# A macaron block on eight cores: one PSUM ring, packed causal tiles, and a causal layer interleaved with another batch's layer

### Which function is being tuned?

```python
x = L0_attn_x                                  # (16, 512, 128), 16 heads of 8
x = x + 0.5 * f_layer(layernorm(x))            # softmax over queries, no mask
x = x + a_layer(layernorm(x))                  # causal softmax attention
x = x + 0.5 * f_layer(layernorm(x))
x = x + 0.5 * fp4_ffn(layernorm(x))            # stage 2 from here on
x = x + linear_attention_mlp(layernorm(x))
x = x + 0.5 * fp4_ffn(layernorm(x))

def f_layer(x):                                # Wq, Wk, Wv, Wo, Wff
    scores = einsum('bqd,bkd->bkq', q, k) / sqrt(128)
    out = einsum('bkq,bkv->bqv', softmax(scores, axis=-1), v)
    z = l2_normalize(l2_normalize(out @ Wo) @ Wff)
    return gelu(z)

def a_layer(x):
    scores = where(j > i, -inf, (q @ k.T) * 8 ** -0.5)
    return softmax(scores) @ v @ out_proj_w.T + out_proj_b
```

### Which lines change?

The eight PSUM banks are divided anew. One ring of six banks serves every product but the value sums; a step of TensorE's list takes the next bank in order and waits until that bank's last reader is through. One bank each is left for the value sums of the f and the causal layers. The maxima of the causal layer are packed: four heads of the first query tile share a bank, two of the second, and one masking product and one reduction serve a whole bank (11 a group of four heads, before 16). Their exponentials are packed to 512 columns in every slot: key block 0 alone (A), blocks 1 and 3 (B), block 2 of two heads (C), so that 40 slots a layer replace 32, and they go to buffers of their own. The exponentials' buffers of the f layer are two instead of four. The spill and the three loads of stacked rows are now separate steps of SyncE's list. All five lists are new: f:0 and f:1 in full first, then a:0, then a:1 with about half of f:2's slots between its own, then the rest of f:2 and f:3. In the last steps of stage 1 and in stage 2 the steps are as before; one buffer (xq_T1) is allotted in stage 2.

```diff
 W4_LOADS, W4_STEPS, W4_COPIES = 5, 10, 4
...
-RING = 4
-NBUF = 4
-SLOTS = 8
-MIDDLE = NG * SLOTS
-A_WIDTH = (2 * SEQ - P, SEQ - P)
+RING = 6
+NBUF = 2
 A_LOADS = 6
+
+
+MAX_SLOTS = ((0, 0, 4), (1, 0, 2), (1, 2, 2), (2, 0, 1), (2, 1, 1), (2, 2, 1), (2, 3, 1),
+             (3, 0, 1), (3, 1, 1), (3, 2, 1), (3, 3, 1))
+EXP_SLOTS = (("A", 0, 1), ("A", 1, 1), ("A", 2, 1), ("A", 3, 1), ("B", 0, 1), ("B", 1, 1), ("B", 2, 1), ("B", 3, 1),
+             ("C", 0, 2), ("C", 2, 2))
+MAXES, EXPS = len(MAX_SLOTS), len(EXP_SLOTS)
+EXPS_OF = {"A": 4, "B": 8, "C": 10}
+BLOCK_OF = ("A", "B", "C", "B")
+RING_STEPS = ("f_xT", "f_q", "f_k", "f_v", "a_weights", "w4", "f_scores", "wo", "zT", "ff", "a_xT", "a_q", "a_k", "a_v",
+              "a_max", "mT", "a_scores", "uT", "cT", "a_wo", "q_xT")
...
 STAGE1_SP = """
-    f_stack:0 f_stack:1 minus:0 a_stack:0 rows:0.0-1 a_stack:1 rows:0.2-3 rows:1.0-3 f_stack:2 f_stack:3
-    f_stack:0 f_stack:1 minus:0 a_stack:0 rows:0.0-1 a_stack:1 rows:0.2-3 rows:1.0-3 f_stack:2 f_stack:3
+    f_spill:0 f_stack:0.0-2 minus:0 f_spill:1 f_stack:1.0-2 a_spill:0 a_stack:0.0-2 rows:0.0-3 a_spill:1 a_stack:1.0-2
+    rows:1.0 f_spill:2 rows:1.1 f_stack:2.0-2 rows:1.2-3 f_spill:3 f_stack:3.0-2
...
 STAGE1_PE = """
+    f_xT:0 f_q:0 f_k:0 f_v:0 a_weights:0 w4:0.0-2 f_xT:1 f_q:1 f_k:1 f_v:1 f_scores:0.0-14 f_av:0.0 f_scores:0.15-16
...
+    a_av:0.8-10 a_scores:0.36 uT:0.0 a_av:0.11 a_scores:0.37-39 uT:0.1 a_av:0.12 uT:0.2 a_av:0.13-15 a_v:1 uT:0.3 cT:0
+    a_max:1.0-3 a_wo:0 a_max:1.4-13 f_xT:2 a_max:1.14-15 f_q:2 mT:1.0 a_max:1.16 f_k:2 f_v:2 a_max:1.17-26
+    a_scores:1.0 a_max:1.27 mT:1.1 a_scores:1.1 a_max:1.28 a_scores:1.2 a_max:1.29 a_scores:1.3 a_max:1.30
+    a_scores:1.4 a_max:1.31 a_scores:1.5 a_max:1.32 a_scores:1.6 a_max:1.33 a_scores:1.7 a_max:1.34 a_scores:1.8
+    a_max:1.35 a_scores:1.9 mT:1.2 a_scores:1.10 a_max:1.36 a_scores:1.11 a_max:1.37 a_scores:1.12 a_av:1.0-1
+    a_max:1.38-39 a_scores:1.13 a_max:1.40 a_scores:1.14 a_max:1.41 a_scores:1.15-16 f_scores:2.0-3 a_max:1.42
+    f_scores:2.4 a_av:1.2-3 a_scores:1.17 a_max:1.43 f_scores:2.5 a_scores:1.18 f_scores:2.6 a_scores:1.19
+    f_scores:2.7-10 mT:1.3 f_scores:2.11-12 a_av:1.4-5 f_scores:2.13 a_av:1.6 f_scores:2.14 f_av:2.0 f_scores:2.15
+    a_av:1.7 f_av:2.1 a_scores:1.20-27 f_av:2.2 a_scores:1.28-30 f_scores:2.16 a_av:1.8 uT:1.0 a_scores:1.31
+    f_scores:2.17 a_scores:1.32 f_scores:2.18 a_av:1.9-10 a_scores:1.33 f_scores:2.19 a_scores:1.34-35 f_scores:2.20
+    a_av:1.11 f_av:2.3 a_scores:1.36 f_scores:2.21 a_scores:1.37 uT:1.1 f_scores:2.22 a_scores:1.38 f_scores:2.23
+    a_av:1.12 uT:1.2 a_scores:1.39 f_scores:2.24 a_av:1.13 f_scores:2.25-28 a_av:1.14-15 f_scores:2.29-30 f_av:2.4
+    uT:1.3 f_scores:2.31 f_av:2.5 cT:1 f_scores:2.32-36 a_wo:1 f_scores:2.37-42 f_av:2.6-7 f_xT:3 f_scores:2.43-45
+    f_q:3 f_k:3 f_scores:2.46 f_av:2.8 f_scores:2.47 f_av:2.9 f_scores:2.48-56 f_av:2.10-11 f_scores:2.57-63 f_v:3
...
+def ring_banks():
+
+    banks = {}
+    for step in steps(STAGE1_PE):
+        if step[0] in RING_STEPS:
+            banks[step] = len(banks) % RING
+    return banks
+
...
-        ps_ring = ctx.enter_context(nc.psum_tensor("scores_ring", [P, RING, SEQ], F32))
-        bank4, ps_misc, bank6, bank7 = (
-            ctx.enter_context(nc.psum_tensor(name, [P, SEQ], F32)) for name in ("bank4", "misc", "bank6", "bank7"))
-        f_av = (bank6, bank4)
-        f_proj = {"q": ps_misc, "k": bank7}
-        a_av, ps_max = bank4, (bank6, bank7)
+        ps_ring = ctx.enter_context(nc.psum_tensor("ring", [P, RING, SEQ], F32))
+        f_av, a_av = (ctx.enter_context(nc.psum_tensor(name, [P, SEQ], F32)) for name in ("f_av", "a_av"))
+        banks = ring_banks()
+
+        def bank(step, n, i=0):
+            return ps_ring[:, banks[step, n, i], :]
...
+        a_pt = {"A": [sb(f"a_expsA{i}", [P, HG, SEQ]) for i in range(2)],
+                "B": [sb(f"a_expsB{i}", [P, HG, SEQ]) for i in range(2)],
+                "C": [sb("a_expsC", [P, HG, SEQ // 2])]}
...
-            def causal(n, q):
-
-                pool.wait_ge(a_exp_done, 4 * (2 * NG * n + q + 1))
-                step = SEQ if q % 2 == 0 else 2 * P
-                for first in (0, step):
-                    block = pt[q % NBUF][:, :, first:first + P]
+            def causal(n, g, c):
+
+                gi, name = NG * n + g, "ABC"[c]
+                pool.wait_ge(a_exp_done, EXPS * gi + EXPS_OF[name])
+                t = a_pt[name][gi % len(a_pt[name])]
+                for first in ((0,), (0, SEQ - P), (0,))[c]:
+                    block = t[:, :, first:first + P]
                     last = pool.affine_select(out=block, in_=block, compare_op=ALU.is_ge, fill=0.0, base=0,
                                               pattern=[[0, HG], [1, P]], channel_multiplier=-1)
                 last.then_inc(a_causal_done, 1)
...
             def a_exps(n, sl):
 
-                q, j = sl // 4, sl % 4
-                hb = 2 * NG * n + q
-                act.wait_ge(a_sc_pe, 32 * n + sl + 1)
-                if j == 0:
-                    if hb >= NBUF:
-                        act.wait_ge(a_av_pe, hb + 1 - NBUF)
-                    else:
-                        act.wait_ge(f_av_pe, HALVES * NB + hb + 1 - NBUF)
-                width = A_WIDTH[q % 2]
-                act.activation(pt[q % NBUF][:, j, 0:width], a_scores(sl)[:, 0:width], ACT.Exp,
-                               scale=ATT_SCALE).then_inc(a_exp_done, 1)
+                g, (name, first, heads) = sl // EXPS, EXP_SLOTS[sl % EXPS]
+                gi, buffers = NG * n + g, a_pt[name]
+                act.wait_ge(a_sc_pe, NG * EXPS * n + sl + 1)
+                if first == 0 and gi >= len(buffers):
+
+                    before = gi - len(buffers)
+                    act.wait_ge(a_av_pe, NT * before + {"A": 1, "B": 4, "C": 3}[name])
+                if first == 0 and n == 0 and g < 2 and name != "C":
+                    act.wait_ge(w4["turned"], 3)
+                act.activation(buffers[gi % len(buffers)][:, first:first + heads, :].rearrange("p j t -> p (j t)"),
+                               bank("a_scores", n, sl), ACT.Exp, scale=ATT_SCALE).then_inc(a_exp_done, 1)
...
             def a_maxima(n, sl):
-                g, part = sl // SLOTS, sl % SLOTS
-                for i in range(2):
-                    dve.wait_ge(a_max_pe, 64 * n + 2 * sl + i + 1)
-                    if part == 0 and i == 0 and NG * n + g >= 2:
-                        dve.wait_ge(a_mp4, NG * n + g - 1)
-                    t, h = part // 2, 2 * (part % 2) + i
-                    dve.tensor_reduce(a_mx[:, g % 2, t, h:h + 1], ps_max[i][:, 0:(t + 1) * P], AX.X,
-                                      ALU.max).then_inc(a_max_done, 1)
+                g, (t, first, heads) = sl // MAXES, MAX_SLOTS[sl % MAXES]
+                gi, width = NG * n + g, (t + 1) * P
+                dve.wait_ge(a_max_pe, NG * MAXES * n + sl + 1)
+                if sl % MAXES == 0 and gi >= 2:
+                    dve.wait_ge(a_mp4, gi - 1)
+                dve.tensor_reduce(a_mx[:, g % 2, t, first:first + heads],
+                                  bank("a_max", n, sl)[:, 0:heads * width].rearrange("p (h w) -> p h w", w=width), AX.X,
+                                  ALU.max).then_inc(a_max_done, 1)
...
+            def take(step, n, i, semaphore, value):
+
+                at = banks[step, n, i]
+                if at in freed:
+                    pe.wait_ge(*freed[at])
+                freed[at] = (semaphore, value)
+                return ps_ring[:, at, :]
...
             def f_scores(n, r):
...
-                elif 64 * n + r >= RING:
-                    pe.wait_ge(f_exp_done, 64 * n + r + 1 - RING)
                 h = g * HG + j
-                pe.matmul(ps_ring[:, r % RING, :], ks[b][0:MROW, h, kb * P:(kb + 1) * P], qs[b][0:MROW, h, :],
+                dst = take("f_scores", n, r, f_exp_done, 64 * n + r + 1)
+                pe.matmul(dst, ks[b][0:MROW, h, kb * P:(kb + 1) * P], qs[b][0:MROW, h, :],
                           start=True, stop=True).then_inc(f_sc_pe, 1)
...
             def a_maxima(n, sl):
...
-                for i in range(2):
-                    h = g * HG + 2 * (part % 2) + i
-                    if 64 * n + 2 * sl >= 2:
-                        pe.wait_ge(a_max_done, 64 * n + 2 * sl + i - 1)
-                    width = (t + 1) * P
-                    pe.matmul(ps_max[i][:, 0:width], qs[n][0:MROW, h, t * P:(t + 1) * P],
-                              ks[n][0:MROW, h, 0:width], start=True, stop=False)
-                    last = pe.matmul(ps_max[i][:, t * P:width], identb[:, :], mask_qk[:, :], start=False, stop=True)
-                    last.then_inc(a_max_pe, 1)
+                dst, width = take("a_max", n, sl, a_max_done, NG * MAXES * n + sl + 1), (t + 1) * P
+                for k in range(heads):
+                    h = g * HG + first + k
```

(140 more changed lines are left out.)

307 lines of the change are left out of this document (131 added, 176 removed).

### Where does the old version spend its time?

One profiled execution on the slowest core, in us unless ns is written; L12 is line 12 of the kernel. 1 busy time (PEld: TensorE's weight loads), 2 busy tenths in 40 slices (PEclk: granted clock), 3 DMA queues, 4 the chain that ended last, 5 costly groups with the idle time before them and its releaser, 6 DMA issues. The chain is left out here.

```text
span 552.9 us, 6893 instructions; the slowest of 8 cores (538.1 to 552.9 us)
## 1 busy us (share of the span) xinstructions
PE 385.7 (70%) x2063; PEld 164.7 (30%) x2063; DVE 418.2 (76%) x968; ACT 312.4 (57%) x781; POOL 175.6 (32%) x244
## 2 busy tenths in 40 slices
PE   0448798787979559978678787883565818487665
PEld 0222113121434234533222121222244403164344
DVE  6788999997887437671699768978788699835874
ACT  1129999997364235666689868992143623333233
POOL 6300711120123202434011101014445499814552
PEclk9859999897969879999899978996587755678589
DMA  4152055005301610003600460000200000000001
GB/s 112 56 132 59 0 136 101 1 30 136 64 2 59 139 34 3 3 1 106 126 0 2 117 113 0 2 1 0 57 2 0 0 0 1 1 0 2 0 1 38
DMA packets 16142, 22.61 MB, mean 41 GB/s; under 512 B 3271, under 2 KB 13386, under 8 KB 15242
## 3 DMA queue, kind: packets, MB, share of 16 engines
q1 hardware_dynamic: 16106, 22.19, 17.7%
HBM read 16.74 MB, written 5.24 MB: 40 GB/s over the span
## 5 line engine op out<-in xcount | busy, mean ns | idle before, releaser
L585 ACT ACTIVATE exps<-scores_ring,f_negmax 128x512 f32<-128x512 f32 x256 | 172.3, 704 | 23.1 <-DVE f_negmax L773 22.2
L773 DVE TENSOR_REDUCE f_negmax<-scores_ring 128x1 f32<-128x512 f32 x256 | 160.1, 679 | 27.5 <-PE scores_ring L967 26.1
L967 PE MATMUL scores_ring<-qs,ks 125*128 125x512 bf16 x256 | 91.7, 407 | 38.7 <-ACT exps L585 28.9
L859 DVE TENSOR_REDUCE a_mx<-bank 128x1 f32<-128x128 f32 (+3 forms) x128 | 56.7, 485 | 32.4 <-PE bank L1004 31.8
L982 PE MATMUL bank<-exps,f_vs 128*32 128x512 f32 x512 | 70.9, 639 | 0.1
L502 POOL TENSOR_TENSOR f_vs<-f_v,f_inv 128x64 f32<-128x64 f32 x32 | 9.4, 294 | 169.5 <-DVE f_inv L780 169.5
L967 PEld LDWEIGHTS scores_ring<-qs,ks 125*128 125x128 bf16 x256 | 21.7, 98 | 132.9 <-ACT exps L585 109.7
L653 ACT ACTIVATE exps<-scores_ring 128x896 f32<-128x896 f32 (+1 forms) x64 | 42.4, 701 | 32.3 <-PE scores_ring L1027 31.8
L585 ACT ACTIVATION_READ_ACCUMULATOR exps<-scores_ring,f_negmax 128x1 f32 x256 | 56.8, 222 | 0.0
L1002 PE MATMUL bank<-ks,qs 125*128 125x128 bf16 (+3 forms) x128 | 36.5, 324 | 6.2 <-DVE a_mx L859 3.4
L1027 PE MATMUL scores_ring<-qs,ks 128*128 128x512 bf16 (+3 forms) x128 | 28.1, 320 | 15.0 <-DMA qs<-a_mrows 10.8
(11 more groups left out here) (229 smaller groups left out, 708.9 us busy)
## 6 DMA issues: line engine op xcount, KB each, us to landing
ks<-scratch_k SPq DMA_DIRECT2D x36, 96.0 KB
qs<-scratch_q SPq DMA_DIRECT2D x12, 288.0 KB
ks<-scratch_k SPq DMA_DIRECT2D x18, 192.0 KB
qs<-scratch_q SPq DMA_DIRECT2D x6, 576.0 KB
scratch_q<-parts_q SPq DMA_DIRECT2D x6, 384.0 KB, 3.1
scratch_k<-parts_k SPq DMA_DIRECT2D x18, 128.0 KB
x<-in_L_attn_x SPq DMA_DIRECT2D x2, 256.0 KB, 3.8
out<-x SPq DMA_DIRECT2D x2, 256.0 KB, 2.3
```

The costliest lines, as they stand in the source:

```text
L585: act.activation(pt[q % NBUF][:, j, i * SEQ:(i + 1) * SEQ], ps_ring[:, r % RING, :], ACT.Exp, bias=f_negmax[:, r % 16:r % 16 + 1], accum_o ...
L773: dve.tensor_reduce(f_negmax[:, r % 16:r % 16 + 1], ps_ring[:, r % RING, :], AX.X, ALU.max, negate=True).then_inc(f_max_done, 1)
L859: dve.tensor_reduce(a_mx[:, g % 2, t, h:h + 1], ps_max[i][:, 0:(t + 1) * P], AX.X, ALU.max).then_inc(a_max_done, 1)
L967: pe.matmul(ps_ring[:, r % RING, :], ks[b][0:MROW, h, kb * P:(kb + 1) * P], qs[b][0:MROW, h, :], start=True, stop=True).then_inc(f_sc_pe, 1)
```

### How fast was the old version?

| what | value |
|---|---|
| median of 3 runs | 552.23 us |
| the profiled execution | 554.84 us |
| its span on the slowest core | 552.9 us |
| spans of the 8 cores | 538.1 to 552.9 us |
| TensorE busy (matmuls) | 385.7 us (70%) |
| VectorE busy | 418.2 us (76%) |
| ScalarE busy | 312.4 us (57%) |
| GpSimd busy | 175.6 us (32%) |
| granted TensorE clock, slowest core | 0.845 |

### What happened to the run time?

Change in run time: -3.1%.

The changed kernel takes 535.79 us (median of 4 runs, 534.44 to 543.4), the kernel before 553.19 us (median of 4): 17.4 us less, ratio 0.969 with a 95% interval of 0.9653 to 0.9727. In the run of 543.4 us, as in a few runs of the other kernels, one die had a lower granted clock and took longer; such runs are left out of every ratio and of the times of the experiments.

A forecast was written before the change was run, and what follows sets the result against it. ScalarE and VectorE nearly bound f:0 and f:1, TensorE sets the floor from 138 to 374 us; 24 us there plus 3 us in f:0 and f:1 make 27 less, so 525 us, between 508 and 546.

The forecast's parts named there:

- interleaving: Causal stretch: f:2 put between the slots of a:1 fills much of the rest of the idle time; no separate size.
- The step that was too high: 138 to 374 us, TensorE floor near 180 us: at 85% busy the 236 us become about 212, 24 less.
- f:0 and f:1: 38 to 138 us, close to bound by ScalarE and VectorE: two more ring banks win only some 3 us.
- The hole of 11.2 us: Causal stretch: one 11.2 us wait for the DMA of the maxima's rows, behind a:1's stacked rows; new list puts them ahead.
- The packing: 138 to 374 us: removes a few us of fixed cost from VectorE and TensorE, adds a little to ScalarE.
- The way it could have gone wrong: Strict-order ring, two exponential buffers: a:0 takes over half of the old 130 us, interleaving wins nothing, 560 us; slower 0.08.

### Why was the prediction right, and where it was too high?

**Direction, range and cause.** The prediction gave 525 us, between 508 and 546, and 84% for faster. The kernel took 535.8 us: the right way and within the range, with 17.4 us of the 27 that the prediction added up. The main cause of the gain is the one it named: one batch's f layer stands between the steps of the other batch's causal layer. With that interleaving alone taken back, ring and packing kept, the kernel took 552.7 us, against 552.9 us for the kernel before: nothing of the gain was left. With 24 score slots between its own, the second causal layer kept ScalarE busy for 39 of 43 us, alone for 24 of 39. These 24 slots cost 6.4 us there and 21.6 us behind it. The Trainium skill says in Perfetto Trace Analysis, section Optimization Strategy, that where the most contended engine changes from one regime to the next, interleaving the regimes may help. The traces agree: before the change ScalarE was busy for 92.4 of 106 us in the later f layers and for 64 of 130 us in the causal ones.

**The step that was too high.** The prediction took the stretch from 138 to 374 us, where TensorE had 187 us of work, took 7 us of work off it, and filled it to 85%: 24 us. Between like marks, from f:1's last to f:3's last exponential on the slowest cores, it gave 226.1 - 209.6 = 16.5 us. By medians of the eight cores it gave 13.2 us (219.7 to 206.5). On the slowest cores TensorE's busy time fell from 177 to 172 us and its share rose from 78% to 82%. Two parts hold the share down, and neither is reached by the interleaving: f:3, 51 us in which TensorE is busy for 36 and ScalarE, with 48, sets the pace; and 26 us between the two causal layers in which TensorE is busy for 20 and ScalarE for 4. In the other 133 of the 210 us TensorE was busy for 116, 87%. One share of 85% for a stretch of unlike parts hid those two, and it is the term of the sum that was too large.

**f:0 and f:1.** The prediction gave them 3 us of gain and looked only at what ran inside. On the slowest cores they took 5.7 us less, but the first exponential came 4.0 us later, since TensorE's list now had the other batch's projections ahead of the first scores: net 1.7 us. By medians they took 3.5 us less (103.1 to 99.6), which is about what was forecast, and started 5.0 us later: net 1.5 us lost. With the projections back between the first score slots, the kernel took 531.3 us, 4.5 us less than the change as made. That order was in the diff, and the prediction did not price it.

**The hole of 11.2 us.** The prediction counted on the wait for the rows of maxima being closed by the new order of the DMA queue. With the third group's rows of maxima put ahead of the other layer's stacked rows in the kernel before, and nothing else changed, it took 552.2 us against 553.2: the wait fell to 2.2 us, and one of 9.0 us for those stacked rows took its place. As a gain by itself the hole was worth next to nothing.

**The packing.** The prediction gave it "a few us of fixed cost". With the maxima unpacked again the kernel took 540.9 us, 5.1 us more, and the traces show 6.9 us by the end of the f layers. That is near the 5.7 us that the two narrow query tiles' reductions add up to less when packed (22.1 to 16.4 us, mean times count); TensorE was also spared 40 masking products.

**The way it could have gone wrong.** The prediction feared that one ring in strict order and two buffers of exponentials would hold everything behind each late reader, and that the first causal layer would take over 65 us. It took 47 us, from f:1's last exponential to its own last. With six banks ScalarE waited for a value product only 4.1 us in all. Held to four f score tiles in flight, the changed kernel took 561.5 us and this wait grew to 13.5 us, so these lists and buffers do lean on the six banks.

**What stays open.** Undone one at a time, interleaving, packing and depth cost 16.9, 5.1 and 25.7 us, far over 17.4 in sum. They lean on one another, and no run gives each a share of its own. Without the interleaving the two causal layers still took 7.8 us less than before (110.1 against 117.9), and f:2, whole behind them, 7.0 us more (61.3 against 54.3). So the 16.9 us are in part a slower f:2 and not only idle time left unfilled; the filling alone is worth some 10 us by estimate, from 24 slots at the pace of f:0 (16 us) against the 6.4 us they cost. With a third of the interleaved slots taken out, the kernel lost 10.6 us, where a third of 16.9 is 5.6, at a granted clock of 0.84 behind the causal layer against 0.96 on seven of the changed kernel's cores; how much of it the clock makes is not shown.

The slowest core gained more than the middle one. Over twelve runs of the kernel before and three of the changed one, the medians of the eight spans fell from 545.6 to 531.0 us, the slowest from 550.7 to 533.3, so that 2.8 of the 17.4 us are cores lying closer together. In the profiled runs the spread lies in f:2 and f:3: f:1's last exponential ended within 4.8 us on the eight cores before and within 2.8 after, f:3's within 11.4 before and 4.1 after. Its cause stays open.

### What carries over to other kernels?

When two kinds of layer leave different engines idle and batches are independent, put one's slots between the other's, and estimate the gain part by part: an engine's average share is capped by the parts that the interleaving doesn't reach. Look at the middle core as well as at the slowest, which may be late for a reason of its own. Price what moves ahead of the first item of a pipeline as time of its own, and look whether a hole closed by reordering one queue comes back as a wait for what was put behind, as it did here. Work lists tuned to one buffer depth are not an experiment on depth when only the depth is changed.

### What did the runs show of the hardware that was not expected?

A VectorE instruction can stand still for the length of GpSimd memsets. In the changed kernel GpSimd cleared two buffers while VectorE ran a 1120-wide operation on one SBUF input (timeline of VectorE, then of GpSimd):

```profile
22.23 6.00 DVE L1253 TENSOR_SCALAR a_expsB<-a_expsA 128x1120 uint32<-128x1120 uint32 x1
```

```profile
20.67 3.51 POOL L505 MEMSET qs<- 128x4096 uint32 x1
24.12 3.51 POOL L505 MEMSET ks<- 128x4096 uint32 x1
```

It took 6.00 us and ended 0.6 us after the second memset. In the kernel before, where shorter memsets of GpSimd ended 0.7 us into it, the same operation took 1.29 us:

```profile
26.39 1.29 DVE L1252 TENSOR_SCALAR exps<-exps 128x1120 uint32<-128x1120 uint32 x1
```

There the long memsets fell on the first normalisation instead, whose four operations took 7.53 us, where the same four took 1.12 us in the changed kernel (VectorE and GpSimd before, then VectorE in the changed kernel):

```profile
6.67 7.53 DVE L752 TENSOR_SCALAR xn<-x,mv,rstd 128x128 f32<-128x128 f32 x4 [1.24 <-POOL rstd L483]
6.60 3.51 POOL L476 MEMSET qs<- 128x4096 uint32 x1
10.04 3.51 POOL L476 MEMSET ks<- 128x4096 uint32 x1
...
8.31 1.12 DVE L777 TENSOR_SCALAR xn<-x,mv,rstd 128x128 f32<-128x128 f32 x4 [2.53 <-POOL rstd L512]
```

The Trainium skill says in SBUF — State Buffer, section Who interferes with whom, that tensor_scalar can run in a mode with two ports, and that VectorE in such a mode and GpSimd share a pair of ports that one of them holds for its whole instruction. The traces agree, and show the wait across two memsets in a row. A product of two SBUF inputs just before it, with the first memset already running, took 1.32 us, as long as its like elsewhere in the kernel (1.32 and 1.33 us): the same section says that a VectorE operation with two SBUF inputs contends with a GpSimd instruction that reads SBUF and not with one that only writes it, and the trace agrees.
